# Graph attention with mixing and experts: another order of scores, scans, one-hots and keys in the edge stages

**Profile.** One profiled execution on the slowest core, in us unless ns is written; L12 is line 12 of the kernel. 1 busy time (PEld: TensorE's weight loads), 2 busy tenths in 40 slices (PEclk: granted clock), 3 DMA queues, 4 the chain that ended last, 5 costly groups with the idle time before them and its releaser, 6 DMA issues. The chain is left out here.

```text
span 3590.9 us, 57945 instructions
## 1 busy us (share of the span) xinstructions
PE 2436.8 (68%) x15613; PEld 2092.5 (58%) x15614; DVE 2144.3 (60%) x6397; ACT 1131.4 (32%) x3915; POOL 2018.5 (56%) x2267
## 2 busy tenths in 40 slices
PE   6367677777677767782666566666666566759898
PEld 4256656556565656662555555655555555648787
DVE  6266666666666656542666565656556566766565
ACT  3123333333333333450222222222222224532222
POOL 4555555555555555255555555555555553626665
PEclk9667776777777777785777777777777777869999
DMA  9544444444444444224444454444444442545433
GB/s 259 157 122 126 136 127 130 128 127 136 126 131 131 135 127 124 67 87 120 144 126 143 131 144 132 137 137 134 137 127 141 133 135 69 182 128 163 146 115 96
DMA packets 282287, 475.28 MB, mean 132 GB/s; under 512 B 69092, under 2 KB 191612, under 8 KB 282020
## 3 DMA queue, kind: packets, MB, share of 16 engines
q0 software_dynamic: 96816, 288.39, 28.8%
q1 hardware_dynamic: 120884, 137.12, 12.8%
q10 hardware_dynamic: 64320, 46.56, 4.1%
HBM read 398.19 MB, written 75.78 MB: 132 GB/s over the span
## 5 line engine op out<-in xcount | busy, mean ns | idle before, releaser
L708 POOL DMA_INDIRECT e_rows<-table,e_idx x1662 | 1582.5, 952 | 1148.8 <-DVE e_msg L748 703.4
L1103 PE MATMUL e_ps_sum<-e_hot,e_msg 128*128 128x128 f32 x6656 | 1120.2, 327 | 459.1 <-issue 340.1
L1103 PEld LDWEIGHTS e_ps_sum<-e_hot,e_msg 128*128 128x128 f32 x6656 | 1024.7, 236 | 543.5 <-issue 481.8
L952 ACT ACTIVATE acc<-e_ps_sum 128x256 f32 x1664 | 640.1, 385 | 1708.4 <-remote 1034.5
L748 DVE TENSOR_TENSOR e_msg<-e_rows,e_ps_pr 128x256 f32<-128x256 f32 x1664 | 658.7, 413 | 32.0 <-remote 12.4
L1083 PE MATMUL e_ps_al<-e_dst_score,e_hotT 128*128 x3328 | 289.0, 183 | 231.9 <-issue 227.6
L1083 PEld LDWEIGHTS e_ps_al<-e_dst_score,e_hotT 128*128 128x128 bf16 x3328 | 228.2, 104 | 298.4 <-issue 247.6
L723 DVE TENSOR_TENSOR e_hot<-e_ps_pr,rel 128x508 f32<-128x508 f32 x416 | 282.6, 679 | 0.0
L737 DVE TENSOR_SCALAR e_hotT<-e_relb,pcolf 128x512 bf16<-128x512 bf16 x416 | 153.7, 370 | 175.8 <-remote 154.7
L780 DVE TENSOR_TENSOR_SCAN e_peak<-e_mark,e_ps_al 128x128 f32<-128x128 bf16 x104 | 43.1, 414 | 241.9 <-remote 238.4
L841 DVE TENSOR_TENSOR e_base<-e_ps_b,e_xr 128x256 f32<-128x256 f32 x50 | 21.2, 425 | 254.7 <-remote 214.4
(11 more groups left out here) (371 smaller groups left out, 3670.9 us busy)
## 6 DMA issues: line engine op xcount, KB each, us to landing
e_relb<-rel_rows SPq DMA_DIRECT2D x104, 512.0 KB
e_rows<-table,e_idx POOLq DMA_INDIRECT x1662
e_eattr<-in_edge_b SPq DMA_DIRECT2D x104, 128.0 KB
e_xT<-turned_x ACTq DMA_DIRECT2D x100, 128.0 KB
e_xr<-in_x ACTq DMA_DIRECT2D x100, 128.0 KB
node<-l_row SPq DMA_DIRECT2D x25, 512.0 KB, 3.0
table<-t_row SPq DMA_DIRECT2D x25, 276.0 KB, 4.2
table<-j_row SPq DMA_DIRECT2D x25, 276.0 KB, 2.4
```

The source lines that it names most:

```text
L708: nc.gpsimd.indirect_dma_start(out=rows[:, (16 * g + k) % RT, :], out_offset=None, in_=table[0:NP], in_offset=bass.IndirectOffsetOnAxis(ap ...
L952: nc.scalar.activation(acc[:, :, bass.ds(at[k + e], P)], ps_sum[pair % 3][:, e], ACT.Copy).then_inc(s["window"], 1)
L1103: op = nc.tensor.matmul(ps_sum[pair % 3][:, e, a], msg[:, (16 * g + k + e) % RM, a * P:a * P + P], hot[:, (4 * g + k // 4) % RH, (k + e) % ...
```

**Timings so far.**

- median of three runs: 3592.71 us (3586.89 to 3599.21)
- the profiled execution, and its span: 3592.71 us, 3590.9 us
- PE, weight loads, DVE, ACT, POOL busy: 2436.8, 2092.5, 2144.3, 1131.4, 2018.5 us
- share of the span: 68%, 58%, 60%, 32%, 56%
- instructions: 57945

**Reference program.**

```python
def gat_conv(x, src, dst, edge_attr, ...):      # 8 heads of 32, two layers of it
    xp = (x @ W).reshape(-1, Hh, C)
    alpha = a_src[src] + a_dst[dst] + a_edge
    alpha = leaky_relu(alpha, 0.2)
    m = segment_max(alpha, dst)
    ex = exp(alpha - m[dst])
    denom = segment_sum(ex, dst)
    alpha = ex / (denom[dst] + 1e-16)
    out = segment_sum(xp[src] * alpha[:, :, None], dst)
    return out.reshape(n_nodes, Hh * C) + bias

xn = layernorm(x)                               # x is 6250 x 256, 106250 edges sorted by dst
x = x + gnn(xn) + mix(xn)                       # mix: linear attention with squared keys and queries
x = x + ffn(layernorm(x))                       # the two best of six experts
```

**Change tried.** At each place k of a step, the calls below stand at other tiles or messages. All four rounds of scores are issued at tile 4 (before: one each at tiles 3, 4, 5 and 6). The scans for the highest score stand at message 4 (2), the scan for the running sum at 6 (5), the whole sums at 7 (6). Turned one-hots stand at messages 12 to 15 (10, 11, 14, 15), keys at tile 13 (15), the mixed block at message 7 (5), and ScalarE's exponentials one place later. No instruction is added or dropped.

```diff
@@ vector engine, step
-                    if layer == 1 and k == 5 and 0 < g <= NB:
+                    if layer == 1 and k == 7 and 0 < g <= NB:
                         mixed(g - 1, p, (g - 1) // 2)
...
-                    if k in (10, 11, 14, 15) and g + 3 < NG:
-                        turned_hots(g + 3, {10: 0, 11: 1, 14: 2, 15: 3}[k])
+                    if k >= 12 and g + 3 < NG:
+                        turned_hots(g + 3, k - 12)
...
-                    if softmax and k == 2 + later(n):
+                    if softmax and k == 4 + later(n):
                         highest(n, p, i if p == 1 else i + 1)
                         less_highest(n, p)
-                    if softmax and k == 5 + later(n):
+                    if softmax and k == 6 + later(n):
                         running(n, p)
-                    if softmax and k == 6 + later(n):
+                    if softmax and k == 7 + later(n):
                         whole(n, p)
-                    if softmax and k == 7 + later(n):
                         inverse(p)
                         probability(n, p)
@@ scalar engine, step
-                    if softmax and k == later(g + 1) - 3:
+                    if softmax and k == later(g + 1) - 2:
                         exps(g + 1, 1 - q)
-                    if g + 2 < NG and k == 13 + later(g + 2):
+                    if g + 2 < NG and k == 14 + later(g + 2):
                         exps(g + 2, q)
@@ tensor engine, step
-                        if k == 15 and block_too:
+                        if k == 13 and block_too:
                             keys(g, q, i)
...
-                    if ahead and k - 3 - later(n) in range(4):
-                        scores(m, q, k - 3 - later(n), j)
+                    if ahead and k == 4 + later(n):
+                        for r in range(4):
+                            scores(m, q, r, j)
```

**Effect.** New time over old: 1.0455, so slower.

The kernel got slower: 3755.14 us (3745.62 to 3760.34) against 3588.02 us before, 8 runs of each. The ratio is 1.0455, with a 95% interval of 1.0436 to 1.0475. The prediction said 3550 us and 3470 to 3630.

What follows compares the result with a forecast made beforehand. No engine was taken as full in the edge stages; VectorE's waits for TensorE's semaphores held up the gathers. Saving 0.4 us in each of 104 groups, 42 us, from 3588.02 us led to 3550 us, 8 times in 10 between 3470 and 3630.

Steps and rivals of the forecast that it cites:

- VectorE stands 7.2 us a group before three semaphores of TensorE, and the gathers wait behind it: Edge stages, 600 to 1400 us: waits before turned one-hots, keys and first scan; gathers wait 6.9 us a group, capping savings.
- A long stop can shrink by one to three us where TensorE is merely late: VectorE's waits on TensorE in edge stages: leads widened to about eight tiles, at 1.6 us a tile, shorten long stops.
- I count 0.4 us of the 6.9 us of a group, 42 us: Edge-stage groups: after most gained lead is lost at the next wait, 104 groups x 0.4 us are saved.
- The danger that was named: Edge stages: TensorE stops at tile 4 for the scan, VectorE for the exponential; 52 us, 3645 us; slower given 0.25.

**Why the prediction was wrong.**

**The main cause.** GpSimd's gathers pace the edge stages, and the change lengthened their wait for free buffers from 703.4 to 867.2 us: 163.8 us of the 168.4 us that the profiled execution grew by. The gathers are no slower (1582.5 and 1584.9 us busy). They stand because VectorE, once it is let go after a stop, has more to do or to wait for before its next message frees a buffer; this second step is shown in part. In the changed kernel two heaps of VectorE's work stand behind one message each: before message 5 of a group (one-hots and the first scan) and before message 8 (sums, inverse, probability, and in layer 1 the mixed block); between them, in layer 1, is the wait for the exponential. With one-hots and probability moved one message later in the changed kernel, two of the heaps were parted, and it took 3718.99 us beside 3642.92 us for the kernel before, 2.1% more instead of 4.55%; the gathers' idle time ahead of messages 5 and 8 went from 4.63 to 1.37 us a group in layer 0, but only from 5.28 to 3.86 us in layer 1, and some came back ahead of other messages: 41% of the idle time that the change had added was gone. Those two ratios come from different chips, so the share of the heaps is only roughly known. In layer 0 TensorE's granted clock is not the cause: the mean of its two levels (1.2 and 2.4 GHz) was 0.74 of the full clock in these edge stages before and after, while they grew from 1324 to 1396 us. In layer 1 it fell from 0.75 to 0.71 while the edge stages grew from 1314 to 1414 us, and what that adds was not tried.

**"VectorE stands 7.2 us a group before three semaphores of TensorE, and the gathers wait behind it": right.** In the first layer those waits did go once the leads (the tiles between TensorE's work and VectorE's use of it) were widened: keys 73.2 to 9.1 us, first scan 46.1 to 5.6 us, turned one-hots 98.7 us to none in the list. What the lead was widened for did happen. The reading took in layer 0 alone; in layer 1 the mixed block was VectorE's largest wait (163.9 us between 1750 and 2750 us), and the sum left it out.

**"A long stop can shrink by one to three us where TensorE is merely late": the step that failed.** This step took TensorE to be late by some microseconds that a longer lead covers, and the runs show another kind of lateness. Many of TensorE's semaphores come late while gathers go out without a pause: of the 480 rises that came over 2 us late in the kernel before, 353 came 1 to 3 us after a run of gathers had ended, and 132 of VectorE's 158 waits of over 2 us ended with no gather being issued. Such a run ends when the buffers run out, since VectorE stands and frees none. In one stop of the changed kernel a pair's sums are recorded as ended at 1011.98 us, a run of twelve gathers without a pause lasts from 1004.03 to 1018.83 us, and the semaphore rises at 1019.55 us. With the gathers left out all of TensorE's semaphores rose within 0.3 us of a recorded end in both layers (43% and 50% did before), and VectorE's standing time in the edge stages fell from 925 to 8 us, in the changed kernel from 1081 to 64 us. A wider lead is then used up before such a stop ends, and VectorE stands at another semaphore. Its standing time in gaps over 0.25 us, both layers together, went from 457 + 468 = 925 to 522 + 559 = 1081 us; only the places changed. On the list of waits of the whole execution, first scan, mixed block, turned one-hots and keys had 238.4, 214.4, 154.7 and 143.2 us, and after the change messages, one-hots and the exponential have 282.2, 260.8 and 246.5 us.

The Trainium skill, "SBUF — State Buffer", section "SBUF: two separate sides", says that DMA and the compute engines use separate ports and cannot slow each other. In this kernel leaving the gathers out took 3648.57 us to 2653.91 us and made every semaphore of TensorE's prompt. The two need not clash, for the runs don't show that a port is held; but whoever reads the rule as "TensorE cannot be late because of gathers" is corrected by the measurement here.

**"I count 0.4 us of the 6.9 us of a group, 42 us": wrong in sign.** The span grew by 168.4/104 = 1.6 us a group. The prediction allowed that most of a gain in lead is lost at the next wait and counted the rest as saved. The sum set a wait's length against the lead ahead of it, and not against the work that stands behind it, before the next message.

**The danger that was named (TensorE stops for the later scan, VectorE for the exponential, 0.5 us a group, 3645 us): right in direction, a third of the size, and TensorE's half of it absent.** TensorE did not stop for the later scan: its idle time before the matmuls that open the scores, which wait for the scan, went from 35.5 to 22.9 us, that before the rest of the scores from 231.9 to 36.4 us, and the scores moved alone cost 0.2%. The exponential did cost: VectorE waited 246.5 us for it, mostly in layer 1. But with the exponentials alone moved back the kernel still took 3758.45 us where the kernel before took 3648.57 us, 3.1% more. Scans and exponentials moved alone cost 2.0%, and there the wait for the exponential was 6.7 us in all. The dearest part alone, turned one-hots with the keys and the mixed block at 3728.5 us against 3591.94 us, was not priced at all: there the turned one-hots stood right ahead of the leaky scores, and 5.44 of the 8.16 us a group for which the gathers stood in layer 0 lay before message 13. In the whole change, where all scores are issued at tile 4, the gathers stood there for 0.1 us at most, so that stop is not what the change lost.

**What stays open.** How gathers hold TensorE's semaphores back, or TensorE itself; the run without gathers takes away their issue and their transfers together, and its granted clock was higher too (0.881 over the execution beside 0.766). Three things speak on it. With gathers all rises of VectorE's and ScalarE's semaphores on record were prompt, so it is not every semaphore. Without gathers TensorE's were prompt at its lower clock too. And of the 171 stretches of over 1.5 us in the changed kernel's edge stages in which TensorE had neither a matmul nor a weight load, 11 have a packet of an instruction queue in them, so most of these stretches did not pass with such a transfer. Without gathers the change still cost 65 us (2653.91 to 2718.67), with TensorE the fullest engine and its scores in one piece at 4.3 us a group instead of 2.7; that this is the whole of those 65 us was not tried.

**What to carry to other kernels.**

Where a paced engine waits for credits from another, count the work and the waits that the other has between two credits, place by place, and keep them even: two pieces of work behind the same credit can cost more than each behind its own. A wait that a lead should cover needs a cause first: look at what else runs while the semaphore is late and what has just stopped when it comes, and only if the lateness is a fixed amount is lead the cure. A wait that vanishes from the list is no gain until the engine that sets the pace stands for less time.

**What was not expected of the hardware.**

- While GpSimd issued gathers back to back, many of TensorE's semaphores stayed down, and rose once the run was over: of 480 late ones 353 rose 1 to 3 us past the end of a run. Without gathers nearly all rose 0.01 us after a recorded end, and with them VectorE's and ScalarE's did too.
- So a recorded end of a matmul can lie 5 us and more ahead of the semaphore that it raises (1013.88 and 1019.55 us or later in one stop), and a row of TensorE can't be set against a waiter's start without that.
- A gather of 128 rows kept GpSimd for 0.95 us and the next followed 0.30 us later, whatever the kernel: 16 of them are 20 us of a group of 26.2 us.
- The scores' 32 matmuls in one piece kept TensorE busy for 399.1 us instead of 289.0 us over the kernel, at the same count and nearly the same time for each (186 and 183 ns).
